# A graph layer on one core: TensorE sorts each batch a step after VectorE's one-hots, with a third buffer for them

**Profile.** The page is one execution under the profiler, slowest core; times in us unless marked ns, Lnnn a source line. Parts: engine busy times, 40 slices in busy tenths (PEclk is TensorE's granted clock), DMA queues, the critical chain, the costliest instruction groups (busy, mean ns, idle before and its releaser), DMA issues.

```text
span 741.6 us, 15561 instructions
## 1 busy us (share of the span) xinstructions
PE 597.1 (81%) x4815; PEld 474.2 (64%) x4815; DVE 479.9 (65%) x1582; ACT 303.1 (41%) x707; POOL 449.4 (61%) x459
## 2 busy tenths in 40 slices
PE   6869657657897789788878887888788999987895
PEld 3446535535775668666656675667566898776784
DVE  6888777776767688667866776677566444222245
ACT  6524213313443335333433343334244656544455
POOL 1037735434776567776477647766577777777740
PEclk9897879878998999899999998998999999999998
DMA  4201101111111111111111111111111212126721
GB/s 99 91 18 51 51 25 29 30 29 30 38 52 44 40 39 53 51 51 44 30 52 54 43 27 52 50 44 44 37 47 47 55 49 55 50 55 43 64 35 44
DMA packets 17077, 34.15 MB, mean 46 GB/s; under 512 B 8118, under 2 KB 9335, under 8 KB 17000
## 3 DMA queue, kind: packets, MB, share of 16 engines
q0 software_dynamic: 14080, 28.86, 17.1%
q1 hardware_dynamic: 2478, 3.36, 1.6%
q10 hardware_dynamic: 442, 0.93, 0.5%
HBM read 30.67 MB, written 2.40 MB: 45 GB/s over the span
## 4 chain that ended last, share of the span: by engine, by line
PE 40%; DVE 38%; issue 9%; POOL 8%; DVEq 3%; DMA 2%; ACT 0%; ACTq 0%
PE seg_ps L651 12%; PE sort_ps L651 12%; DVE load_hot L1102 11%; POOL q_rows L643 8%; PE e_ps L651 7%; DVE agg L1163 6%; PE pre_ps L651 6%; DVE row_hot L1098 3%; DVE col_hot L1097 3%; PE turn_ps L756 3%; DVEq L1155 2%; DVE count L964 2%; DVE place L999 1%; DMA q_rows<-q_table,q_index 1%; DVE place L1003 1%
## 5 line engine op out<-in xcount | busy, mean ns | idle before, releaser
L643 POOL DMA_INDIRECT q_rows<-q_table,q_index x440 | 445.8, 1013 | 264.6 <-issue 121.3
L531 ACT ACTIVATE h<-pre_ps,eb_sb 128x512 f32<-128x512 f32 x110 | 75.6, 688 | 386.6 <-PE seg_ps L651 372.5
L1163 DVE TENSOR_TENSOR agg<-agg,seg_ps 128x125 f32 x416 | 93.5, 281 | 188.5 <-PE seg_ps L651 186.9
L651 PE MATMUL sort_ps<-load_hot,row_hot 125*128 125x400 bf16 (+4 forms) x425 | 91.3, 358 | 79.8 <-DVE load_hot L1102 65.9
L651 PE MATMUL pre_ps<-hotT,p_table 128*128 128x128 bf16 x1320 | 139.9, 224 | 0.1
L651 PE MATMUL pre_ps<-ident_f,q_rows 128*128 128x128 f32 x440 | 126.4, 287 | 10.2 <-DMA q_rows<-q_table,q_index 10.0
L651 PE MATMUL seg_ps<-hot,e 128*128 128x125 f32 x880 | 133.1, 298 | 1.3 <-ACT e L537 1.3
L651 PE MATMUL e_ps<-w_sb,h 128*128 128x128 f32 x880 | 128.3, 289 | 0.0
L651 PEld LDWEIGHTS pre_ps<-hotT,p_table 128*128 x1320 | 118.0, 102 | 10.3 <-issue 0.9
L651 PEld LDWEIGHTS e_ps<-w_sb,h 128*128 128x128 f32 x880 | 107.2, 192 | 25.1 <-issue 25.1
L651 PEld LDWEIGHTS seg_ps<-hot,e 128*128 128x128 f32 x880 | 117.7, 208 | 2.1 <-ACT e L537 2.1
(11 more groups left out here) (184 smaller groups left out, 473.7 us busy)
## 6 DMA issues: line engine op xcount, KB each, us to landing
q_rows<-q_table,q_index POOLq DMA_INDIRECT x440
q_table<-q_in_sb SPq DMA_DIRECT2D x1, 784.0 KB
x_sb<-in_x_dram ACTq DMA_DIRECT2D x1, 700.0 KB
q_table<-q_in_sb SPq DMA_DIRECT2D x1, 616.0 KB
out_dram<-x_sb SPq DMA_DIRECT2D x1, 364.0 KB
out_dram<-x_sb SPq DMA_DIRECT2D x1, 224.0 KB
w_in<-in_edge_weight_dram SPq DMA_DIRECT2D x1, 185.9 KB
dst_i<-in_dst_dram SPq DMA_DIRECT2D x1, 185.9 KB
```

Source lines behind the costliest of these rows:

```text
L531: A.activation(h1[:, m % 2, :], pre_ps[m % 2][:], ACT.Silu, bias=eb1_sb[:, 0:1]).then_inc(h1_ready, 1)
L643: P.indirect_dma_start(q_rows[:, g % RING, j, :], None, q_table, bass.IndirectOffsetOnAxis(ap=q_index[:, GT * g + j:GT * g + j + 1], axis= ...
L651: return nc.tensor.matmul(o, lhsT, rhs, start=start, stop=stop, **kw)
L1163: D.tensor_tensor(o, o, seg_ps[:, j * LO:(j + 1) * LO], ALU.add).then_inc(agg_added, 1)
```

**Old kernel.**

- median of 3 runs: 743.57 us (742.9 to 748.73)
- profiled execution, its own time: 743.42 us
- its span: 741.6 us
- TensorE matmul, busy: 597.1 us (81%)
- VectorE, busy: 479.9 us (65%)
- ScalarE, busy: 303.1 us (41%)
- GpSimd, busy: 449.4 us (61%)
- GpSimd's gathers of `q_rows`: 440, mean 1013 ns, idle before them 264.6 us, of which issue 121.3 us
- from 200 to 580 us: busy TensorE, VectorE, GpSimd: 312.0, 263.2, 258.5 us (254 gathers)
- granted TensorE clock in that stretch, of full speed: 0.95

**Task.**

```python
edge_in = jnp.concatenate([h[row], h[col], dist], axis=1)      # row = src, col = dst
e = jax.nn.silu(edge_in @ eW1 + eb1)                           # 129 -> 128
e = jax.nn.silu(e @ eW2 + eb2)                                 # 128 -> 128
agg = jax.ops.segment_sum(e, row, num_segments=h.shape[0])
node_in = jnp.concatenate([h, agg], axis=1)
out = jax.nn.silu(node_in @ nW1 + nb1) @ nW2 + nb2
return _layernorm(x + out)
```

**Change tried.** TensorE's table gets each batch of chunks 3 to 8 one step later than VectorE's (`later` is 1; chunks 1 and 2 keep 0). The buffers of `row_hot`, `col_hot` and `load_hot` are three, not two, and VectorE's wait for a buffer looks three batches back. `hT` and `hid_sb`, used by the nodes' layers at the end, now lie in the memory of `load_hot`. The steps of chunk 3's batches are spread a little wider. A chunk's closing matmul goes with its last batch, one step later; VectorE's reading of the sorted chunk stays in its step from chunk 4 on, and moves from step 14 to 16 for chunk 3.

```diff
+SORTS = 3
...
-def sorts(k, *steps):
+def sorts(k, later, *steps):
+
     for i, s in enumerate(steps):
         at(VECTOR, s, (SORT, k, i))
-        at(TENSOR, s, (SORT, k, i))
+        at(TENSOR, s + later, (SORT, k, i))
...
-    sorts(1, 0, 0, 1, 1, 1)
+    sorts(1, 0, 0, 0, 1, 1, 1)
...
-    sorts(2, 4, 4, 5, 5, 6, 6, 6)
+    sorts(2, 0, 4, 4, 5, 5, 6, 6, 6)
...
-    sorts(3, 10, 10, 11, 11, 12, 12, 13, 13)
+    sorts(3, 1, 10, 10, 11, 12, 12, 13, 14, 14)
     at(VECTOR, 10, (WINDOW, 3, 0))
-    at(TENSOR, 13, (CLOSE, 3, 0))
-    at(VECTOR, 14, (READ, 3, 0))
+    at(TENSOR, 15, (CLOSE, 3, 0))
+    at(VECTOR, 16, (READ, 3, 0))
...
-        sorts(k, *steps)
-        last = steps[-1]
+        sorts(k, 1, *steps)
+        last = steps[-1] + 1
         at(TENSOR, last, (CLOSE, k, 0))
-        at(VECTOR, last + 2, (READ, k, 0))
+        at(VECTOR, last + 1, (READ, k, 0))
...
-SIGNALLED = [n for n, s in enumerate(SORT_STEP) if s < 2 or SORT_STEP[n + 2:n + 3] == [s]]
+SIGNALLED = [n for n, s in enumerate(SORT_STEP) if s < 2 or SORT_STEP[n + SORTS:n + SORTS + 1] == [s]]
...
-        row_hot = sb("row_hot", [EP, 2, BATCH, SLOT], BF16)
-        col_hot = sb("col_hot", [EP, 2, BATCH, CMAX], BF16)
-        load_hot = sb("load_hot", [EP, 2, BATCH, V, CMAX], BF16)
+        row_hot = sb("row_hot", [EP, SORTS, BATCH, SLOT], BF16)
+        col_hot = sb("col_hot", [EP, SORTS, BATCH, CMAX], BF16)
+
+        load_hot_sb = sb("load_hot", [128, SORTS * BATCH * V * CMAX // 2])
+        load_hot = load_hot_sb[0:EP, :].bitcast(BF16).rearrange("p (q m v c) -> p q m v c", q=SORTS, m=BATCH, v=V)
+        hT = load_hot_sb[:, 0:4 * GT * LO].rearrange("p (n l) -> p n l", n=4)
+        hid_sb = load_hot_sb[:, 4 * GT * LO:6 * GT * LO].rearrange("p (n l) -> p n l", n=2)
...
-        hT = sb("hT", [HID, 4, GT * LO])
         hT_first = sb("hT_first", [HID, LO])
-        hid_sb = sb("hid_sb", [HID, 2, GT * LO])
...
-                    last = mm(sort_ps[k % 2][:, :, 0:c], row_hot[:, n % 2, b, :], load_hot[:, n % 2, b, :, 0:c],
+                    last = mm(sort_ps[k % 2][:, :, 0:c], row_hot[:, n % SORTS, b, :], load_hot[:, n % SORTS, b, :, 0:c],
...
-                q, c0 = n % 2, COL0[k] + a
-                if n >= 2:
-                    if n - 2 in SIGNALLED:
-                        dve.wait_ge(sort_mm, SIGNALLED.index(n - 2) + 1)
+                q, c0 = n % SORTS, COL0[k] + a
+                if n >= SORTS:
+                    if n - SORTS in SIGNALLED:
+                        dve.wait_ge(sort_mm, SIGNALLED.index(n - SORTS) + 1)
                     else:
-                        dve.wait_ge(step_ready, SORT_STEP[n - 2] + 1)
+                        dve.wait_ge(step_ready, SORT_STEP[n - SORTS] + 1)
```

**Outcome.** The kernel now needs 7.9% less time.

The changed kernel takes 684.0 us, the median of 10 runs (682.86 to 689.7), against 743.47 us for the kernel before in the same comparison. The ratio is 0.9211, with a 95% interval of 0.9184 to 0.9238: 59 us less. The forecast was 701 us, between 688 and 721, so the direction was right and the gain was larger than the range allowed.

The account below looks back on a forecast made before the run. The prediction took TensorE and VectorE in turn to bound the kernel before, and GpSimd's gathers to limit the gain: 743.6 less 53 us of GpSimd's waits, plus 10 us that stay, gives 701 us, 8 times in 10 between 688 and 721.

Parts of the forecast that it names:

- the engines took turns: Middle of the run: TensorE and VectorE alternate; TensorE loses 52.6 us in 43 waits for one-hots between 200 and 580 us.
- VectorE had room to run a step ahead: 200 to 580 us: VectorE is occupied 4.3 us a step, while TensorE without the wait needs 5.1 us.
- GpSimd's gathers would become the limit: Sorting steps of the middle: four gathers cost 5.3 us a step, slightly more than TensorE's 5.1 us.
- the chunks sorted before 200 us: Chunks before 200 us: held by VectorE's scans and totals, so no gain was counted there.
- The sum by GpSimd's own account: Whole-run time from GpSimd's waits between 200 and 580 us: 743.6 - 53 + 10 = 701 us.
- 53 us of GpSimd's waits: 200 to 580 us: gathers can give back 35.0 us waiting for TensorE's buffers and 18.1 us for the index.
- 10 us of them: Start of the middle stretch: the six-deep ring is full, so an estimated 10 us of GpSimd's waits stay at first.
- The way to the other side: Sorting steps: VectorE's work bunches, TensorE's wait moves to segment sums and offsets, third-chunk reading is later; about 745 us.

**Why the prediction had the direction right and the gain too small.**

**The main cause.** The change makes the kernel faster because TensorE no longer waits, in each step that sorts a batch of chunks 3 to 8, for the one-hots that VectorE makes in the same step. With that lag of one step taken back, and the old steps of the third chunk with it, but the third buffer and the shared memory kept, the kernel took 742.3 us against 743.5 before and 684.0 after. With the lag kept and two buffers, it took 689.7 us. A plain sorting step of the middle went from 5.82 to 4.72 us where TensorE waited for no rows; the five steps in which a chunk's first batches are sorted went from 56.1 to 23.5 us in all.

**What was right.** The prediction said that the engines took turns, that VectorE had room to run a step ahead, and that GpSimd's gathers would become the limit. TensorE's wait for one-hots from 200 to 540 us fell from 47.0 to 1.5 us:

```profile
PE sort_ps L651 <- DVE load_hot L1102: 47.0, 37, 4.5
```

```profile
PE sort_ps L656 <- DVE load_hot L1107: 1.5, 3, 1.1
```

VectorE did have the room: it still waits 61.5 us there for segment sums. And with one gather in four left out, the changed kernel fell to 644.0 us while the kernel before only fell to 724.3.

**The step that failed.** The prediction counted nothing for the chunks sorted before 200 us, because VectorE's scans and totals held them. For the third chunk this was false, and it was worth 19.9 us: with that chunk planned as before and all else changed, the kernel took 703.9 us against 684.0 (medians; the two traced executions differ by 16.0 us), and that is the forecast of 701 within half a per cent. (For the first two chunks, which get no lag, nothing was gained after their sorts began, as forecast.) The scans do come before the third chunk's batches, but the batches themselves, in steps 10 to 13, ran in the same alternation as all later ones. The trace of the kernel before showed it. Its waits (waiting line, releaser, total, times, longest) from 156 to 206 us, in which TensorE works steps 10 to 15:

```profile
POOL q_rows L643 <- PE seg_ps L651: 16.9, 4, 9.6
DVE agg L1163 <- PE seg_ps L651: 14.6, 5, 5.9
...
PE sort_ps L651 <- DVE agg_at L1036: 5.5, 1, 5.5
PE sort_ps L651 <- DVE load_hot L1102: 5.3, 6, 1.2
```

and in the kernel after from 153 to 186 us, the same steps:

```profile
DVE agg L1168 <- PE seg_ps L656: 1.4, 1, 1.4
...
PE sort_ps L656 <- DVE agg_at L1041: 1.0, 1, 1.0
POOL q_rows L648 <- PE seg_ps L656: 0.9, 1, 0.9
```

Each engine waited for the other (14.6 us on VectorE's side, 10.8 on TensorE's), and GpSimd for both, 16.9 us. TensorE's wait for `agg_at` looks like one for the window's values, but it is the same alternation, as the chain before shows (start, duration, what):

```profile
161.69 1.17 DVE load_hot L1102 x3
162.86 0.13 DVE p_at L1035
162.99 0.15 DVE agg_at L1036
163.19 3.94 PE sort_ps L651 x12
```

The step's first two batches of one-hots end 0.33 us before the sort, and the sort waits for them as well. The wait for one-hots by its own row, 5.3 us, was too small a measure of what the alternation cost there. A further part is the clock. The kernel before, from 156 us, in stretches (busy time of TensorE, weight loads, VectorE, ScalarE, GpSimd, then the granted clock, the DMA share and GB/s):

```profile
156.00:163.00 7.00, 1.70 (x14) 1.18 (x11) 6.96 (x24) 1.24 (x4) 3.06 (x3) 0.95 0.13 37
163.00:167.00 4.00, 3.81 (x13) 1.87 (x14) 0.55 (x2) 0.00 (x0) 0.00 (x0) 0.50 0.00 0
167.00:171.00 4.00, 4.00 (x32) 3.62 (x31) 1.55 (x6) 1.65 (x5) 1.11 (x2) 0.73 0.00 0
```

and the kernel after:

```profile
156.00:163.00 7.00, 5.99 (x53) 4.66 (x52) 6.81 (x22) 3.91 (x8) 5.26 (x5) 1.00 0.14 40
163.00:167.00 4.00, 4.00 (x39) 3.23 (x38) 4.00 (x14) 2.27 (x5) 3.02 (x3) 1.00 0.21 57
```

Before, TensorE was busy for 1.70 of the 7 us while it waited for the first one-hots, and then had its twelve sort matmuls at a granted clock of 0.50, the lower of its two levels, 1.2 GHz: they took 3.94 us. After, it was kept busy, the clock stayed at 1.00, and the same twelve took 2.08 us.

Of the third chunk's 19.9 us, 15.1 are the lag's: with the wider spread and the later reading but no lag in that chunk the kernel took 699.1 us. The other 4.8 us, to 703.9 us with the old steps, are the spread's and the reading's, and are near the noise.

**The sum by GpSimd's own account.** The forecast said that at most 53 us of GpSimd's waits between 200 and 580 us could go, and kept 10 us of them back. None was left: the kernel after has no wait of a gather for TensorE or for the index after 200 us. Over the whole run its waits for TensorE fell from 81.9 to 28.4 us, those for the index after the first gather from 18.4 to 0, and the first gather started 3.8 us earlier, 75.7 us together. Of this, 18.2 us are waits for TensorE between 47 and 200 us, which the forecast put at nothing; before and after:

```profile
POOL q_rows L643 <- PE seg_ps L651: 46.6, 10, 11.6
```

```profile
POOL q_rows L648 <- PE seg_ps L656: 28.4, 6, 8.7
```

Two costs were not in the sum. A gather that waits for another engine shows no issue gap of its own: 401 gathers had one of 0.30 us before and 437 after, so the issue rose by 10.7 us. And the gathers themselves rose from a mean of 1013 to 1029 ns, 7.0 us over 440. So the last gather starts 75.7 - 10.7 - 7.0 = 58 us earlier (714.4 and 656.3 us), and the span is 57.2 us shorter. (Of the first gather's 3.8 us a part is the difference of one execution from another: in another run of the same code up to that point it started at 46.5 us, 1.4 us earlier than before.) That the part of the sum after 200 us came out nearly right, 43 us forecast and 39.6 measured with the third chunk planned as before, is luck in part. The 10 us were held back for waits that would stay, and none stayed; the two costs that took their place, 17.7 us over the run, were not foreseen.

**The way to the other side** did not occur. It was said that segment sums would come late and TensorE's wait would only move. TensorE's waits for VectorE's other results between 200 and 580 us, `ge`, `dest_row` and `total`, hardly changed (6.0, 4.8 and 4.5 us before, 5.1, 4.4 and 4.4 after).

**What to carry to other kernels.**

When two engines hand work to each other inside one step, and each has slack in the step as a whole, shifting the consumer by a step takes the wait away; two buffers may do, if the producer already waits for the end of the consumer's previous step for another reason. Look for the alternation in every stretch by what all engines wait for and not by one row, since the same handover can be put down to another tile that came last. Then ask what sets the pace next: here it is the gathers, 254 in 340 us or 5.4 us for the four of a step, and a change to TensorE's part of the middle should now bring little. That was not tested.

**What was new about the hardware.**

A gather can take longer when VectorE is busy. By the timelines of the kernel after, 53 of the 440 gathers had no VectorE instruction of over 0.06 us beside them, and none of these took over 1.0 us; of the other 387, 114 did. It depends on the instruction: in the kernel before, 79 of the 106 gathers beside the making of `load_hot` took over 1.0 us, but 5 of the 132 beside an addition to `agg`, which reads PSUM. In the kernel after, the gathers between 200 and 480 us, with VectorE busy 84% of the time, took 1.05 us on the mean; between 500 and 580 us, with VectorE busy for 27.81 of 80 us, 0.99 us, and 59 of 62 there took 0.94 us. Of its seven gathers over 1.7 us, five overlap one of VectorE's scans and two an operation of 1.82 us on `x_sb`. GpSimd's timeline of the kernel after:

```profile
421.57 0.94 POOL L648 DMA_INDIRECT q_rows<-q_table,q_index  x1 [0.30 <-issue]
...
424.07 2.13 POOL L648 DMA_INDIRECT q_rows<-q_table,q_index  x1 [0.30 <-issue]
```

and VectorE's at the same time:

```profile
424.00 1.45 DVE L969 TENSOR_TENSOR_SCAN count<-ones,in_win 125x624 bf16<-125x624 f32 x1
```

The gather began 0.07 us after the scan and ended 0.75 us after it, 2.13 us instead of 0.94. Over the whole run the gathers take 452.7 us, where 440 at the median of 0.946 us would take 416; these 36 us (30 in the kernel before) stood partly off the chain before and are mostly on it now. The Trainium skill, "SBUF — State Buffer", section "SBUF: two separate sides", says that VectorE and GpSimd share a pair of ports under an exclusive lock, which VectorE takes in some of its operations only (those in a 2-port mode, or with two SBUF inputs against a GpSimd operation that reads SBUF), and that GpSimd can't write descriptors while VectorE holds it. That stretched gathers come only beside VectorE's instructions, and hardly beside the additions to `agg`, agrees with that. No trace tells which operations hold the lock, and no run here changed VectorE's operations alone, so that the lock is the cause is not shown.

The Trainium skill, "Perfetto Trace Analysis", section "DMA Instruction — SWDGE (GPSIMD)", says that the profile's end of such a transfer is the end of descriptor generation and not of the movement. The trace agrees: a gather's row is 0.94 us long, while the rows landed 2.5 us after issue at the median in the kernel with two buffers. The limit that the change ran into is therefore one of instructions, 0.94 us and 0.30 us of issue for each 128 rows, and not of bytes: the DMA engines were busy 19% of the time from 200 to 480 us.
